# Attention prologue: first chunk ahead, ScalarE makes the splits' second parts, value products between score tiles, first placement ahead of loads

**Profile.** How to read it: one execution, slowest core, us unless ns; L and a number is a source line. 1 busy time by engine, 2 the same in 40 slices (tenths; PEclk the granted TensorE clock), 3 DMA queues, 4 the chain that set the end, 5 groups by cost and what they waited for, 6 DMA issues and landing times. The chain is left out here.

```text
span 2195.8 us, 54297 instructions
## 1 busy us (share of the span) xinstructions
PE 2109.6 (96%) x21396; PEld 1306.9 (60%) x21396; DVE 1943.7 (89%) x2648; ACT 1763.6 (80%) x2142; POOL 1152.2 (52%) x507
## 2 busy tenths in 40 slices
PE   7999999995999999999999999999999999999996
PEld 3333333323666666666666666666676666666663
DVE  7899999535999999999999999999999999999984
ACT  2455656784889999899998899988999989998873
POOL 2100000005767666676676676666766667666650
PEclk8999999998999999999999999999999999999998
DMA  5011200000111111111111111111111111111111
GB/s 149 25 34 34 82 6 7 2 1 25 40 40 38 51 46 34 44 37 49 50 37 43 30 49 56 34 40 30 58 50 37 34 34 55 49 40 32 40 31 29
DMA packets 54961, 87.98 MB, mean 40 GB/s; under 512 B 16373, under 2 KB 37683, under 8 KB 54707
## 3 DMA queue, kind: packets, MB, share of 16 engines
q1 hardware_dynamic: 54707, 84.46, 13.8%
HBM read 29.51 MB, written 4.19 MB: 15 GB/s over the span
## 5 line engine op out<-in xcount | busy, mean ns | idle before, releaser
L1056 POOL TENSOR_TENSOR prod_s<-qk_n,tab 128x1024 f32<-128x1024 f32 x192 | 450.4, 2367 | 506.7 <-DVE qk_n L1212 506.7
L1506 PE MATMUL pj<-wqkv_sb,xs 128*128 128x512 f32 x1152 | 568.2, 616 | 9.8 <-ACT xs L1361 4.7
L1151 POOL TENSOR_TENSOR rnorm<-ssum,minus_half 128x32 f32<-128x32 f32 x96 | 521.2, 5430 | 9.2 <-issue 7.5
L705 ACT ACTIVATE probs<-st 128x1024 f32<-128x1024 f32 (+3 forms) x320 | 273.7, 894 | 170.4 <-PE st L792 89.7
L625 DVE TENSOR_REDUCE mpart<-sc 128x1 f32<-128x512 f32 (+3 forms) x560 | 337.4, 668 | 32.3 <-PE sc L770 16.1
L1506 PEld LDWEIGHTS pj<-wqkv_sb,xs 128*128 128x128 f32 x1152 | 196.9, 191 | 169.6 <-issue 156.5
L1219 DVE TENSOR_TENSOR prod_c<-qk_n,tab 128x1024 f32<-128x1024 f32 x192 | 234.6, 1222 | 4.0 <-POOL tab L1144 0.7
L1226 DVE TENSOR_TENSOR prod_c<-prod_c,prod_s 128x1024 f32<-128x1024 f32 x192 | 234.8, 1223 | 3.3
L1200 DVE TENSOR_REDUCE ssum<-squares 128x16 f32<-128x1024 f32 x192 | 224.7, 1211 | 4.0 <-ACT squares L1372 4.0
L1515 PEld LDWEIGHTS tb<-ident,prod_c 128*128 128x128 f32 x1536 | 176.1, 141 | 84.7 <-issue 84.5
L1372 ACT ACTIVATE squares<-pj 128x1024 f32<-128x1024 f32 x192 | 196.7, 1024 | 28.2 <-PE pj L1506 25.9
(11 more groups left out here) (159 smaller groups left out, 3782.2 us busy)
## 6 DMA issues: line engine op xcount, KB each, us to landing
v_odd<-v_even SPq DMA_DIRECT2D x96, 384.0 KB, 3.5
v_odd<-v_even SPq DMA_DIRECT2D x96, 128.0 KB, 3.4
wqkv_sb<-in_L_ffn_Wqkv_dram SPq DMA_DIRECT2D x18, 512.0 KB, 3.7
q_rows<-q_parts SPq DMA_DIRECT2D x48, 96.0 KB
k_rows<-k_parts SPq DMA_DIRECT2D x9, 384.0 KB
wo_sb<-in_L_ffn_Wo_dram SPq DMA_DIRECT2D x6, 512.0 KB, 4.1
rot<-const_rot_dram SPq DMA_DIRECT2D x1, 2048.0 KB, 11.5
w_sb<-in_L_ffn_W_dram SPq DMA_DIRECT2D x6, 341.0 KB
```

The costliest lines, as they stand in the source:

```text
L705: a.activation(probs[n % 2][:, 2 * r:2 * r + 2, off:BANK], st_bank[r][:, :, off:BANK], ACT.Exp, scale=float(DK) ** -0.5).then_inc(exp_done ...
L1056: eng.tensor_tensor(dst[:, :, ::-1, :], src, table.broadcast_to([P, HEADS, 2, DIM_HEAD // 2]), ALU.mult).then_inc(sin_done[p], 1)
L1151: g.tensor_tensor(rnorm[:].rearrange("p k h -> p (k h)"), ssum[:].rearrange("p k h -> p (k h)"), minus_half[:, 0:2 * HEADS], ALU.pow).then ...
L1506: last = pe.matmul(pj[:, r * BANK:(r + 1) * BANK], xs[s][:], wqkv_sb[:, cols], start=True, stop=True)
```

**Starting point.**

- median of 3 runs: 2200.06 us
- lowest, highest: 2200.03, 2204.5 us
- profiled execution: 2197.67 us, span 2195.8 us
- TensorE (PE) busy over the span: 2109.6 us, 96%
- VectorE (DVE) busy: 1943.7 us, 89%
- ScalarE (ACT) busy: 1763.6 us, 80%
- GpSimd (POOL) busy: 1152.2 us, 52%

**Computes.**

```python
x = L0_attn_x                                   # (1, 2048, 128)
# _L0_attn_ref(layernorm(x), w_attn, w_proj):
qkv = jnp.einsum('btc,oc->bto', x, w_attn)      # q, k, v: 16 heads of 8
attn = jnp.einsum('bhqd,bhkd->bhqk', q, k) * DK ** (-0.5)
attn = softmax(where(causal mask, -inf, attn))
out = jnp.einsum('bhqk,bhkd->bhqd', attn, v) -> (b, t, c)
out = jnp.einsum('btc,oc->bto', out, w_proj)
x = x + _layernorm(attention)
x = x + _layernorm(_L0_ffn_ref(_layernorm(x), ...))   # six layers, DEPTH = 6
```

**Change tried.** The first chunk is normalised right behind its statistics, before the second chunk's statistics, and its projections stand ahead of the turning of the second chunk. Of each split the second part (`b[:, 1, :]`) is made by ScalarE from `rest`; VectorE takes the two differences, for both projections of a chunk together. ScalarE copies the next chunk's turned rows behind these. The value projections, one chunk each, are placed behind the score tiles 1, 3, 5 and 7. On SyncE the placement of block 0's maxima stands ahead of the loads of block 2 and of the stores of chunk 3.

```diff
--- before.py
+++ after.py
@@ -529,11 +529,11 @@
                     load_first_keys(1)
                     store_queries(2)
                     store_keys(2)
+                    place_max(0)
                     load_queries(2)
                     load_first_keys(2)
                     store_queries(3)
                     store_keys(3)
-                    place_max(0)
                     load_queries(3)
                     load_first_keys(3)
                     load_keys(1)
@@ -591,31 +591,41 @@
 
                 @block.vector
                 def _(v):
-                    def split(u):
-
-                        b, r = part[u % NB], rest[u % 2]
+                    def first_rest(u):
                         v.wait_ge(p1_made, u + 1)
-                        v.tensor_tensor(r[:], proj[u % 2], b[:, 0, :], ALU.subtract).then_inc(r1_made, 1)
-                        v.wait_ge(r1_made, u + 1)
-                        v.tensor_copy(b[:, 1, :], r[:]).then_inc(p2_made, 1)
+                        if u >= 2:
+                            v.wait_ge(r2_made, u - 1)
+                        v.tensor_tensor(rest[u % 2][:], proj[u % 2], part[u % NB][:, 0, :], ALU.subtract).then_inc(r1_made, 1)
+
+                    def third_part(u):
+                        b = part[u % NB]
                         v.wait_ge(p2_made, u + 1)
-                        v.tensor_tensor(b[:, 2, :], r[:], b[:, 1, :], ALU.subtract).then_inc(r2_made, 1)
+                        v.tensor_tensor(b[:, 2, :], rest[u % 2][:], b[:, 1, :], ALU.subtract).then_inc(r2_made, 1)
+
+                    def split_chunk(c):
+                        for u in (2 * c, 2 * c + 1):
+                            first_rest(u)
+                        for u in (2 * c, 2 * c + 1):
+                            third_part(u)
 
                     def normalise(n):
                         apply0(v, n, yrow_tiles(n), xin_tiles(n)).then_inc(rows_normed, 1)
 
                     v.memset(o_bank[:], 0.0).then_inc(o_zeroed, 1)
-                    for n in range(NG):
+                    def statistics(n):
                         v.wait_ge(x_loaded[n], 16)
                         stats0(v, n, xin_tiles(n))
-                        if n >= 1:
+
+                    statistics(0)
+                    normalise(0)
+                    for n in range(1, NG):
+                        statistics(n)
+                        if n >= 2:
                             normalise(n - 1)
-                        if n >= 3:
-                            split(2 * n - 6)
-                            split(2 * n - 5)
+                            split_chunk(n - 2)
                     normalise(NG - 1)
-                    for u in range(max(0, NQK - 6), NQK):
-                        split(u)
+                    for c in range(NG - 2, NG):
+                        split_chunk(c)
 
                     def maxima(b, u):
                         hh, ii, kc = units_of(b)[u]
@@ -662,13 +672,16 @@
                     take_turned(0)
                     take_turned(1)
                     for n in range(NG):
-                        if n + 2 <= NG:
-                            take_turned(n + 2)
                         for u in (2 * n, 2 * n + 1):
                             a.wait_ge(proj_full, u + 1)
                             if u >= NB:
                                 a.wait_ge(parts_stored[u - NB], 16 * (1 if u % 2 else PARTS))
                             a.activation(part[u % NB][:, 0, :], proj[u % 2], ACT.Copy).then_inc(p1_made, 1)
+                        for u in (2 * n, 2 * n + 1):
+                            a.wait_ge(r1_made, u + 1)
+                            a.activation(part[u % NB][:, 1, :], rest[u % 2][:], ACT.Copy).then_inc(p2_made, 1)
+                        if n + 2 <= NG:
+                            take_turned(n + 2)
                     a.wait_ge(v_ones, 1)
                     for n in range(NG):
                         a.wait_ge(v_full, n + 1)
@@ -726,15 +739,15 @@
                     turn_tiles(0)
                     turn_tiles(1)
                     for n in range(NG):
-                        if n + 2 <= NG:
-                            turn_tiles(n + 2)
                         pe.wait_ge(turn_free, n + 2)
                         for u in (2 * n, 2 * n + 1):
                             if u >= 2:
                                 pe.wait_ge(r1_made, u - 1)
                             pe.matmul(proj[u % 2], w_t[:, u % 2, :], xn_t[:, n * BANK:(n + 1) * BANK],
                                       start=True, stop=True).then_inc(proj_full, 1)
-                    for n in range(NG):
+                        if n + 2 <= NG:
+                            turn_tiles(n + 2)
+                    def project_values(n):
                         if n >= 2:
                             pe.wait_ge(v_free, n - 1)
                         for j in range(4):
@@ -832,6 +845,8 @@
                     pe.wait_ge(o_zeroed, 1)
                     for k in range(FIRST_TURN):
                         scores_qk(k)
+                        if k % 2 == 1 and k // 2 < NG:
+                            project_values(k // 2)
                     turn_max(0)
                     for k in range(FIRST_TURN, FIRST):
                         scores_qk(k)
```

**Outcome.** Slower: a run takes 0.65% more time than it did.

The kernel became slower, by 0.65%: 2212.97 us (median of 5 runs, 2209.04 to 2215.33) against 2200.03 us (5 runs, 2197.73 to 2204.5). The ratio is 1.0065 with a 95% interval of 1.0051 to 1.0079. The profiled execution took 2209.04 us, with a span of 2207.2 us, 11.4 us more than that of the kernel before.

The account below looks back on a forecast made before the run. One chain through the first 50 us was taken to set the end, with TensorE busy almost without a gap afterwards. 3.3 us lost against about 1.5 expected back gave 2200.1 + 1.9 = 2202 us, between 2195 and 2207.

Parts of the forecast that it names:

- the sum: Whole kernel: 3.3 us lost, about 1.5 expected back, 2200.1 + 1.9 = 2202 us; chance of slower 0.30, same 0.43.
- the mechanism on SyncE: Block 2's loads wait behind the placement, issued until 44.1 and landed at 47 us; first key-by-query tile 3 us later.
- the gain ahead of it: Before the placement: VectorE sheds eight casts (3.4 us), first chunk normalises 1.5 us earlier, maxima come 0.5 to 1.5 us earlier.
- The first chunk's head start: At the first rows: the first chunk was to be normalised about 1.5 us earlier.
- this longer chain: Turning copies queue behind ScalarE's second parts, so later chunks form a longer chain of copies; last split at about 29.9 us.
- The value products were taken as hidden: At the first score tiles: products of about 0.9 us a chunk, mostly hidden between tiles paced by VectorE's 0.55 us maxima.
- The clock gave nothing back: TensorE's clock, 0.65 in 40 to 60 us: value products between tiles may keep it up, returning 1 to 4 us.

**Why the prediction was wrong.**

I predicted 2202 us (2195 to 2207) and no clear difference; the kernel took 2212.97 us against 2200.03. The direction of the sum, slower, was right, and so was the mechanism on SyncE; the gain ahead of it did not come, and the size was far off.

**The main cause is the order on SyncE: the placement of the first block's maxima ahead of loads that TensorE needs first.** SyncE works through its list in order, so the loads of block 2, formerly out by 36.7 us, waited for the maxima and were issued from 43.93 to 47.37 us. TensorE's own list has block 2's first tiles ahead of the first key-by-query tile, and it stood 6.12 us for the keys. With the placement put back alone, the changed kernel's first key-by-query tile came at 46.13 instead of 52.45 us and its time fell from 2212.97 to 2204.78 us. With the placement moved alone in the kernel before, that tile came at 49.88 instead of 44.19 us and the time rose from 2200.38 to 2206.21 us (ratio 1.0020, interval 1.0001 to 1.0040). The prediction had this step: 5.3 us of issue behind the maxima, as measured (42.03 to 47.37), 3 us to land (measured 3.6, 47.37 to 51.00), and the tiles of block 2 in the way. It put the first key-by-query tile at 47.5 us; it came at 52.45. Of these 5 us, about 3.2 are the placement's start (42.03 instead of 38.8), 0.6 the landing, and 1 the tiles of block 2, for which it allowed 0.5 us and which took 1.45 (51.00 to 52.45), as they had before the change (42.75 to 44.19).

**The step that failed is the gain ahead of it.** I expected the maxima 0.5 to 1.5 us earlier, as VectorE loses eight casts of 0.43 us and the first chunk is normalised 1.5 us earlier. They came 2.35 us later (row maxima at 39.51 instead of 37.16 us). Before the change VectorE's work did set the last split: it was busy for 14.75 of the 15.3 us from 15 to 30.3. In the changed kernel it no longer did: it was busy for 13.25 of the 17.4 us from 15 to 32.4 and waited for the rest. In the changed order a chunk's copy of turned rows stands behind the former chunk's second parts, which stand behind VectorE's differences, which stand behind the projections: a loop through three engines, with copies at 16.34, 21.82 and 26.36 us, about 5 us a chunk, where they were 4 apart (12.61, 16.68, 20.40). TensorE waited 1.7 to 2.1 us in each turn of it, and was granted less of its clock around these waits: 0.74 in 16 to 20 us, 0.84 in 20 to 24 and 0.50 in 29 to 31, where the kernel before had 1.00 in all three. How much of the loop's length is the lower clock was not separated. The last split ended at 32.44 us; I had named this longer chain and put its end at 29.9, 2.5 us too early. With the order of all three engines and the placement put back, and ScalarE still making the second parts, the last split ended at 27.93 us, 2.4 us earlier than before the change, so the order is the cause and not the second parts. The first chunk's head start came to 0.2 us at the copy of its turned rows (9.98 instead of 10.19 us): its normalisation started 1.7 us earlier, beside GpSimd's clearing of a buffer, and took 2.59 instead of 1.11 us.

**The value products were taken as hidden.** In the changed kernel they are hidden in part: from the first maximum to the row maxima it took 7.15 us instead of 6.17. With them in one piece ahead of the first tile it was 6.17 us again, but the maxima began so much later that the first key-by-query tile came 2.6 us later still. Where the splits were early (27.93 us), the maxima with the products between their tiles stretched from 6.17 to 9.04 us, and the first key-by-query tile came at 45.94 us, hardly better than 46.13. Before the change they cost 0.6 us at most, as TensorE did them while VectorE was still splitting, and VectorE stood for 0.61 us between its last split and its first maximum.

**The clock gave nothing back.** I counted on 1.5 us, as value products between the tiles may keep it up. TensorE did stay at 2.4 GHz longer: a score tile's matmul over 384 columns still took 0.33 us at 41.18 us and 0.50 at 42.11, where in the kernel before it took 0.53 us at 38.61 already. But VectorE's maxima pace these tiles (about 0.56 us each), so nothing was gained. Then it was granted 0.50 in 50 to 60 us, so it was at 1.2 GHz on both sides of the wait, and it rose about 8 us later than before, just as much later as everything else. From the first key-by-query tile (8.26 us late) to the attention's end (8.28 us late) nothing was gained or lost.

**3 us were lost where the diff has nothing.** The stage behind the attention took 1699.4 us instead of 1696.3. It took 1699.4 to 1699.6 us in every variant that kept ScalarE's second parts, and 1696.7 us with the placement moved alone. In each layer 0.29 us is lost ahead of one and the same ScalarE instruction, six times and 1.7 us in all. With eight idle ScalarE activations added to the kernel before, and nothing else, the layer took 270.51 us instead of 270.22, as in the changed kernel. With the placement moved alone the layers started 12 us later and took 270.22 us. So a ScalarE program that is eight activations longer ahead of the layers is enough to bring the 0.29 us; that it is by where the later instructions lie is argued, from this one length. The Trainium skill, in "Runtime: NRT & Kernel Launch", section "Instruction fetch mechanics", says that instructions are fetched in blocks of 256 and that a taken branch whose target lies outside the two blocks held has to wait for a fetch. No run here shows a fetch. The other 1.4 us of the stage's 3.1 were not traced to their cause: they lie between the attention's end and the first of these instructions, where the changed kernel took 138.57 us instead of 137.19, but they do not follow the diff: with the placement moved alone this stretch took 138.60 us and the whole stage only 1696.7, and with the placement put back 137.19 and 1699.4.

In sum, of 8.3 us at the first key-by-query tile 6.3 are the placement's order, and 1.9 are left with the placement put back. These 1.9 belong to the order of rows and projections and to the value products together: with that order put back too, and the products still between the tiles, the tile came only 0.2 us earlier (45.94 us). No run had the old order, the products in one piece and ScalarE's second parts, which would say what those second parts are worth at that tile. The windowed stage's 3.1 us make it 11.4 in the profiled executions; the last 1.6 of the 12.9 us are spread, as the median lies 3.9 us above the profiled execution for the changed kernel and 2.4 us for the one before.

**What to carry to other kernels.**

An issue list worked through in order is a schedule: before a waiting transfer is moved up, count what stands behind it, when it was issued until now, and which engine's list needs it before the data of the one moved up. Relieving the engine that sets the pace by work on another engine can close a loop through three engines whose period is longer than the work that was saved: here VectorE set the pace before the change and stood waiting after it. And orders of several engines that were laid out together must be moved, or undone, together: half undone the changed order was 9 us slower (2213.71 against 2204.78 us).

**What the runs showed of the hardware.**

- An unchanged loop took 0.29 us more in each of its turns (270.22 to 270.51 us) when ScalarE's program had eight activations more ahead of it; the idle time ahead of one activation grew from 0.32 to 0.61 us with no wait named.
- A VectorE instruction that normalises a tile of 128 by 128 took 2.02 us instead of 0.34 where it ran beside GpSimd's clearing of a buffer, which took 2.02 us itself. It was so in all four profiles that have the first chunk normalised at that place; the row statistics in the same place before the change took no longer than elsewhere (0.87 us for four).
- The granted clock differed between kernels in stretches where their work is nearly the same. With the placement moved alone the first key-by-query tile was 5.69 us late but the attention ended 10.5 us late, with 0.80 of the clock granted in 400 to 425 us, where the kernel before had 1.00; the kernel with eight activations more had its first tile 0.3 us early and its attention end 2.5 us late, with 0.86 in the same stretch.
